# Statistics of the residual stream moved from VectorE to ScalarE in a gated cross-attention and quantised FFN block

**Profile.** One profiled execution on the slowest core, in us unless ns is written; L12 is line 12 of the kernel. 1 busy time (PEld: TensorE's weight loads), 2 busy tenths in 40 slices (PEclk: granted clock), 3 DMA queues, 4 the chain that ended last, 5 costly groups with the idle time before them and its releaser, 6 DMA issues.

```text
span 1161.7 us, 15477 instructions
## 1 busy us (share of the span) xinstructions
PE 1021.7 (88%) x4868; PEld 490.2 (42%) x4868; DVE 910.8 (78%) x1512; ACT 554.7 (48%) x889; POOL 142.2 (12%) x134
## 2 busy tenths in 40 slices
PE   2889998999599999999999999999200999999998
PEld 2545554555244444444444444444000344444443
DVE  6789898886788888886688889999999945555551
ACT  4353545434123333233499998766799512112220
POOL 2243556455100000000000000000000000000000
PEclk9989999999799999999999999999655999999999
DMA  9865858574856566665989993224898444444440
GB/s 257 261 136 109 218 100 207 116 177 100 190 163 185 185 199 197 182 199 203 237 275 295 300 293 155 112 90 162 189 366 294 181 153 171 165 151 156 151 175 36
DMA packets 203408, 217.68 MB, mean 187 GB/s; under 512 B 145379, under 2 KB 157795, under 8 KB 201315
## 3 DMA queue, kind: packets, MB, share of 16 engines
q1 hardware_dynamic: 201344, 216.57, 61.8%
q10 hardware_dynamic: 2018, 0.59, 0.2%
HBM read 105.98 MB, written 76.55 MB: 157 GB/s over the span
## 4 chain that ended last, share of the span: by engine, by line
PE 71%; DVE 12%; issue 9%; ACT 3%; POOL 2%; DMA 2%; ACTq 0%; POOLq 0%; DVEq 0%
PE bank L1247 43%; PE bank L1283 19%; PE bank L1299 3%; PE bank L1198 3%; PE bank L1169 2%; DVE arena L527 2%; DVE arena L383 1%; ACT arena L962 1%; PE bank L1184 1%; DMA arena<-in_L_xattn_kv_w 1%; POOL arena L1337 1%; DVE arena L507 1%; PE bank L1186 1%; DVE arena L542 1%; DVE arena L540 1%
## 5 line engine op out<-in xcount | busy, mean ns | idle before, releaser
L1247 PE MATMUL bank<-arena 128*128 x2304 | 497.5, 379 | 2.7 <-DMA arena<-arena 2.7
L1247 PEld LDWEIGHTS bank<-arena 128*128 128x128 f16 x2304 | 225.4, 98 | 274.7 <-issue 3.2
L1048 ACT ACTIVATE arena<-bank,arena 128x512 f32<-128x512 f32 x180 | 126.5, 703 | 194.2 <-PE bank L1247 190.8
L1283 PE MATMUL bank<-arena 128*128 128x512 f16 x1008 | 217.7, 379 | 0.0
L1283 PEld LDWEIGHTS bank<-arena 128*128 128x128 f16 x1008 | 98.6, 98 | 118.9
L1110 ACT ACTIVATE arena<-arena 128x1024 int16<-128x1024 f32 x42 | 48.2, 1149 | 160.7 <-DMA arena<-up_scratch 136.8
L857 DVE SCALAR_TENSOR_TENSOR arena<-arena 128x1024 int16<-128x1024 int16 x48 | 61.4, 1280 | 75.1 <-ACT arena L1110 74.7
L1198 PE MATMUL bank<-arena 128*128 128x512 f16 x384 | 90.8, 388 | 8.3 <-DMA arena<-arena 8.2
L1169 PE MATMUL bank<-arena 128*128 128x512 f16 x384 | 89.4, 384 | 7.1 <-DVE arena L527 3.3
L666 DVE TENSOR_REDUCE arena<-arena 128x1024 f32 (+1 forms) x48 | 58.4, 1216 | 40.8 <-ACT arena L1048 40.8
L1255 PE MATMUL bank<-arena 128*128 128x512 f16 x38 | 12.8, 514 | 87.7 <-DVE arena L840 80.7
(11 more groups left out here) (196 smaller groups left out, 1257.2 us busy)
## 6 DMA issues: line engine op xcount, KB each, us to landing
arena<-up_scratch SPq DMA_DIRECT2D x84, 512.0 KB, 5.0
gate_scratch<-arena SPq DMA_DIRECT2D x48, 512.0 KB, 2.7
arena<-gate_scratch SPq DMA_DIRECT2D x48, 512.0 KB, 5.1
up_scratch<-arena SPq DMA_DIRECT2D x48, 512.0 KB, 3.7
h_scratch<-arena SPq DMA_DIRECT2D x8, 1024.0 KB, 4.3
arena<-h_scratch SPq DMA_DIRECT2D x8, 1024.0 KB, 4.8
arena<-in_x SPq DMA_DIRECT2D x7, 1024.0 KB, 8.1
out<-arena SPq DMA_DIRECT2D x7, 1024.0 KB, 4.4
```

The lines of the kernel that those rows point to most:

```text
L1048: nc.scalar.activation(STG[:, k % 3, o % 2, :], banks[o % MM][:, :], ACT.Copy, scale=(u_undo if up else g_undo)[:, o:o + 1]).then_inc(stg_ ...
L1247: last = nc.tensor.matmul(banks[o % MM][:, :], W[:, o, a, k, :], XT[:, cx, x_part, k, :], start=i == 0, stop=i == 3 * KD - 1)
L1283: last = nc.tensor.matmul(banks[par * TPC + tt][:, :], part[:, par, o, tt * P:(tt + 1) * P], WD[:, o // KD, :, a, o % KD, :], start=i == 0 ...
```

**Old kernel.**

- time, median of 3: 1163.81 us
- the profiled execution's own time: 1163.87 us
- its span in the trace: 1161.7 us
- TensorE busy over the span: 1021.7 us (88%)
- VectorE busy: 910.8 us (78%)
- ScalarE busy: 554.7 us (48%)
- GpSimd busy: 142.2 us (12%)
- first and last residual start: 78.1 and 306.6 us

**Computes.**

```python
def act_qdq(x):                       # one scale over the whole tensor
    scale = jnp.maximum(jnp.max(jnp.abs(x)) / 32767.0, 1e-12)
    return jnp.clip(jnp.round(x / scale), -32768.0, 32767.0) * scale

x = x + jnp.tanh(g_xattn[0]) * xattn(_layernorm(x), ctx_1024, mask)   # 4 heads of 128, rope, softmax
n = act_qdq(_layernorm(x))                                            # mean, variance, largest |.|
up   = act_qdq(n @ lpbq_dequant(w_up).T)                              # 512 -> 1536
gate = act_qdq(n @ lpbq_dequant(w_gate).T)
gate = act_qdq(gate * fixed_qdq_u16(sigmoid(gate)))
x = x + jnp.tanh(g_ffn[0]) * (act_qdq(gate * up) @ lpbq_dequant(w_down).T)
```

**Modification.** The statistics of h are computed in another way. The residual's own instruction gives the row's sum by its accumulator. ScalarE then computes |sum - 512 h| with its absolute value (512 times the distance from the mean), and squares it with an accumulator, which gives the variance. VectorE takes one maximum of the distances in place of a bn_stats, a maximum, a minimum and a bn_aggr. The residual of tile m is taken in slot m+1, between the row maximum and the rope product, and the maximum of the distances is the last thing in the slot. The two rope products of a head (with the cosines and with the sines) become one instruction of twice the length that reads the bank twice. To make room for the distances, the buffer for the peak of w_down has one piece instead of two, so its twelve pieces are loaded one by one, one a slot; the store of h is issued two slots later. After the loop the variance comes from the squares, and the mean and the largest distances are scaled by 1/512.

```diff
-        QC = view(72 * KB, [2, NH, CHUNK], F32)
-        QS = view(88 * KB, [2, NH, CHUNK], F32)
+        QCS = view(72 * KB, [2, 2, NH, CHUNK], F32)
+        QC, QS = QCS[:, 0], QCS[:, 1]
...
-        M_RAW = view(200 * KB, [2, D], F32)
+        M_RAW = view(200 * KB, [D], F32)
+        DEV = view(202 * KB, [D], F32)
...
-                for buf, k in ((QC, 0), (QS, 1)):
-                    last = nc.vector.scalar_tensor_tensor(buf[:, par, n, :], banks[QB[h % 2]][:, :], q_undo,
-                                                          TAB[:, par, k, :], ALU.mult, ALU.mult)
-                last.then_inc(roped, 1)
+                nc.vector.scalar_tensor_tensor(QCS[:, :, par, n, :], banks[QB[h % 2]][:, :].unsqueeze(1).broadcast_to([P, 2, CHUNK]),
+                                               q_undo, TAB[:, par], ALU.mult, ALU.mult).then_inc(roped, 1)
...
                 nc.vector.scalar_tensor_tensor(H[:, m, :], banks[OB[m % 2]][:, :], o_gate, H[:, m, :],
-                                               ALU.mult, ALU.add).then_inc(h_ready, 1)
-
-            def statistics(m):
-
-                dve.wait_ge(h_ready, at(m))
-                posted(nc.vector.bn_stats(BN_H[:, m, :], H[:, m, :]))
-                nc.vector.tensor_reduce(hmax[:, m:m + 1], H[:, m, :], axis=AX.X, op=ALU.max)
-                nc.vector.tensor_reduce(hmin[:, m:m + 1], H[:, m, :], axis=AX.X, op=ALU.min).then_inc(h_stats, 1)
-                dve.wait_ge(steps, n_steps[0])
-                posted(nc.vector.bn_aggr(MV_H[:, m, :], BN_H[:, m, :]))
+                                               ALU.mult, ALU.add, accum_out=h_sum[:, m:m + 1]).then_inc(h_ready, 1)
+
+            def furthest(m):
+
+                dve.wait_ge(dev_ready, at(m))
+                nc.vector.tensor_reduce(h_top[:, m:m + 1], DEV, axis=AX.X, op=ALU.max).then_inc(h_stats, 1)
...
                 if m > 0:
-                    statistics(m - 1)
+                    residual(m - 1)
                 if m + HEAD_AHEAD < TILES:
                     rope(m + HEAD_AHEAD)
...
-                if m == M_FIRST + 3 * M_PIECES // 2 + 1:
+                if m == M_FIRST + M_PIECES + 1:
                     dve.wait_ge(w_summed, at(M_PIECES - 1))
                     step(nc.vector.tensor_reduce(w_row, M_SUM, axis=AX.X, op=ALU.max), "w_row")
-                residual(m)
-            statistics(TILES - 1)
+                if m > 0:
+                    furthest(m - 1)
+            residual(TILES - 1)
+            furthest(TILES - 1)
...
+            def deviations(m):
+
+                act.wait_ge(h_ready, at(m))
+                act.wait_ge(h_stats, at(m - 1))
+                act.wait_ge(squared, at(m - 1))
+                nc.scalar.activation(DEV, H[:, m, :], ACT.Abs, bias=h_sum[:, m:m + 1],
+                                     scale=-float(D)).then_inc(dev_ready, 1)
+                act.wait_ge(dev_ready, at(m))
+                nc.scalar.activation(SQUARES, DEV, ACT.Square, scale=1.0 / D,
+                                     accum_out=h_squares[:, m:m + 1]).then_inc(squared, 1)
...
-                j, e = divmod(m - M_FIRST, 3)
-                if 0 <= j < M_PIECES // 2 and e < 2:
-                    i = 2 * j + e
-                    act.wait_ge(ld_peak, (j + 1) * 16)
-                    nc.scalar.activation(M_RAW[:, i % 2, :], M_RAW[:, i % 2, :], ACT.Abs,
-                                         accum_out=M_SUM[:, i:i + 1]).then_inc(w_summed, 1)
+                if m > 0:
+                    deviations(m - 1)
+                if M_FIRST <= m < M_FIRST + M_PIECES:
+                    act.wait_ge(ld_peak, (m - M_FIRST + 1) * 16)
+                    nc.scalar.activation(M_RAW, M_RAW, ACT.Abs,
+                                         accum_out=M_SUM[:, m - M_FIRST:m - M_FIRST + 1]).then_inc(w_summed, 1)
                 for t in softmax_at(m):
                     probs_high(t)
+            deviations(TILES - 1)
             nc.scalar.activation(ca, ident[:, 0:BATCH], ACT.Sqrt)
             root_of("var_h", "root_var_h", rb, ra)
```

More of the change, by code:

```diff
@@ L132, in flamingo_kernel @@
         p_acc = small([UNITS])
+        SQUARES = small([D], BF16)
         V_RAW = view(184 * KB, [3, D], F32)
@@ L140, in flamingo_kernel @@
         BN_X = view(STATS, [TILES, 6], F32)
-        BN_H = view(STATS + 768, [TILES, 6], F32)
         st = [view(STATS + 1536 + 128 * i, [TILES], F32) for i in range(20)]
         MV_X = view(STATS + 1536, [TILES, 2], F32)
-        MV_H = view(STATS + 1536 + 256, [TILES, 2], F32)
-        r_x, nmr_x, ra, rb, rd, hmax, hmin, r_h, c_h = st[4:13]
-        mean_x, var_x, mean_h, var_h = MV_X[:, :, 0], MV_X[:, :, 1], MV_H[:, :, 0], MV_H[:, :, 1]
+        r_x, nmr_x, ra, rb, rd, h_top, mean_h, r_h, c_h = st[4:13]
+        h_sum, h_squares = st[2:4]
+        mean_x, var_x = MV_X[:, :, 0], MV_X[:, :, 1]
         W_BMAX, W_RECIP, W_BSCALE = (view(STATS + 4672 + 768 * i, [3, D // BLOCK], F32) for i in range(3))
@@ L185, in flamingo_kernel @@
         OW = view(194 * KB, [NH, D], F32)
-        VT = view(202 * KB, [BATCH, CTX], F32)
+        VT = view(184 * KB + 768, [BATCH, CTX], F32)
         a0 = STATS + 1536 + 2560 + 64
@@ L281, in flamingo_kernel @@
             "norm_ready", "prh_ready", "prl_ready", "attn_ready", "h_ready", "h_stats"))
+        dev_ready, squared = event("dev_ready"), event("squared")
         xi_ready, xh_ready, xl_ready = (event(n) for n in ("xi_ready", "xh_ready", "xl_ready"))
@@ L623, in _ @@
                     (gate_blocks, gate_scales, gate_ints)[i](g)
-                if m == M_FIRST + 3 * M_PIECES // 2 + 1:
+                if m == M_FIRST + M_PIECES + 1:
                     dve.wait_ge(w_summed, at(M_PIECES - 1))
                     step(nc.vector.tensor_reduce(w_row, M_SUM, axis=AX.X, op=ALU.max), "w_row")
-                residual(m)
-            statistics(TILES - 1)
-            dve.wait_ge(h_stats, at(TILES - 1))
[L632 to L637, removed]
+                if m > 0:
+                    furthest(m - 1)
+            residual(TILES - 1)
+            furthest(TILES - 1)
+            dve.wait_ge(squared, at(TILES - 1))
+            step(nc.vector.tensor_scalar(ra, h_squares, 1.0 / D, 1e-5, ALU.mult, ALU.add), "var_h")
+            dve.wait_ge(h_stats, at(TILES - 1))
+            posted(nc.vector.tensor_scalar(mean_h, h_sum, 1.0 / D, None, ALU.mult))
+            posted(nc.vector.tensor_scalar(h_top, h_top, 1.0 / D, None, ALU.mult))
             dve.wait_ge(asteps, AS["root_var_h"])
@@ L642, in _ @@
             step(nc.vector.scalar_tensor_tensor(r_h, rd, 1.5, r_h, ALU.add, ALU.mult))
-            step(nc.vector.tensor_tensor(hmax, hmax, r_h, ALU.mult))
-            step(nc.vector.tensor_reduce(x_row, hmax, axis=AX.X, op=ALU.max), "x_row")
+            step(nc.vector.tensor_tensor(h_top, h_top, r_h, ALU.mult))
+            step(nc.vector.tensor_reduce(x_row, h_top, axis=AX.X, op=ALU.max), "x_row")
             dve.wait_ge(peaks, PK["x"])
@@ L1455, in _ @@
             for m in range(TILES):
-                if m >= TPC and m % TPC == 0:
+                if m > TPC and m % TPC == 2:
                     c = m // TPC - 1
-                    sp.wait_ge(h_ready, at(m - 1))
+                    sp.wait_ge(h_ready, at(m - 3))
                     sp.dma_start(h_dram[c], H[:, c * TPC:(c + 1) * TPC, :]).then_inc(st_h, 16)
@@ L1466, in _ @@
                     sp.dma_start(W_RAW[1], gate_src[1]).then_inc(ld_w[1], 16)
-                i, e = divmod(m - M_FIRST + 2, 3)
-                if 0 <= i < M_PIECES // 2 and e == 0:
+                if M_FIRST - 1 <= m < M_FIRST - 1 + M_PIECES:
+                    i = m - M_FIRST + 1
                     sp.wait_ge(psteps, PS["vw13"])
-                    sp.wait_ge(w_summed, at(2 * i - 1))
-                    sp.dma_start(M_RAW.rearrange("p a d -> p (a d)"), flat_src[:, bass.ts(i, 2 * D)]).then_inc(ld_peak, 16)
+                    sp.wait_ge(w_summed, at(i - 1))
+                    sp.dma_start(M_RAW, flat_src[:, bass.ts(i, D)]).then_inc(ld_peak, 16)
                 if m + ROW_AHEAD < TILES:
@@ L1703, in peak_chunk @@
     return {0: CHUNKS - 1, CHUNKS - 1: 0}.get(i, i)
-ACT_EVENTS = {"w_summed", "whi_ready", "ghi_ready", "xn_ready", "xnh_ready", "exp_ready", "prh_ready", "stg_ready",
+ACT_EVENTS = {"w_summed", "dev_ready", "squared", "whi_ready", "ghi_ready", "xn_ready", "xnh_ready", "exp_ready", "prh_ready", "stg_ready",
               "gi_ready", "sig_ready", "sig2_ready", "ua_ready", "ga_ready", "ui_ready"}
```

**Forecast.** TensorE's idle time in the attention loop, some 16 us, was taken as all that an easier VectorE can win. 6 us won less 2 us for ScalarE gave 4 us less: 1159.5 us forecast, range 1152 to 1167.

**Outcome.** The edit hardly moved the run time (-0.28%).

The changed kernel takes 1162.25 us (median of 9), the kernel before on the same chips 1164.92 us: a ratio of 0.9972 (95% interval 0.9959 to 0.9985), 2.7 us less. The profiled execution's span is 1160.5 us against 1161.7; the one before (1163.87 us) was 1.0 us under its median, the changed one (1162.32 us) at it.

A forecast was written before the change was run, and what follows sets the result against it.

The forecast's parts named there:

- 6 us back before 225 us: Attention loop: of the 9 us that TensorE idles before 225 us, 6 return as VectorE gets room for its bursts.
- 1.7 us a tile off VectorE: Attention loop: statistics dropped, one maximum gained and rope products joined take about 1.7 us off each tile of some 7.4.
- 1.4 us a tile on ScalarE, 2 us net: Two added passes before probs_high, about 1.4 us a tile, mostly hidden; 2 us net charged for gate-weight and last tiles.
- the wait that the forecast named there, for the DMA: Last tiles: output waits 4.6 us for the DMA behind the chain that ScalarE's added passes enter.
- Nothing for the end of the stage: End of the stage: absolute value, square and root take about as long as the old statistics, so nothing is counted.
- the slower end: ScalarE's 1.4 us enter the chain in twelve gate tiles and the last six, 25 us: about 1172 us; slower had 0.15.
- faster by over 0.3%: Whole kernel: the outcome given most, chance 0.58, against 0.27 for within 0.3% and 0.15 for slower.

**Why the prediction was right, and which terms were off.**

**Main cause.** The change takes 42 us of work off VectorE (910.8 to 868.5 us) and puts the same 42 us on ScalarE (554.7 to 596.9). The relief was worth far more than was measured: with the old statistics cut to 16 of each row's 512 elements, so that VectorE was relieved by 46 us (864.8) and ScalarE got nothing, the kernel took 9.9 us less (1155.35 us, ratio 0.991), and the first gate product, which ends the stage, started 12.4 us sooner. The change won 2.7 us, 3.5 us at that mark. Most of what it gave back is the length of ScalarE's two new passes: with the change as it is, but those passes on 16 elements, the first gate product started 5.3 us sooner than with whole passes (313.01 against 318.30 us) and the ratio was 0.9935. That is 5.3 of the 9.0 us between the change and the free relief. Of the remaining 3.7 us, 1.0 was there at the first query behind output 0, ahead of any of the passes (77.26 us against 76.23), 1.2 lie between output 24 (of 32) and the last residual, and 1.2 behind the last residual, where a table load of 1.28 us stands on the path in the one and in ScalarE's idle time in the other.

**What the relief is worth: 6 us back before 225 us.** The forecast took the idle time of TensorE before 225 us, 9 us, and gave two thirds of it back. From 75 to 225 us TensorE idled for 4.9 us in the changed kernel against 9.1 before, 4.2 us less, and with the relief alone for 2.2. Output 24, at 266.6 us before, came 5.1 us sooner, and with the relief alone 9.5 us. The mechanism was right: the 4.6 us in which TensorE waited for the rope product vanished. What the forecast left out is the clock: of the 9.5 us some 1.7 is the granted clock, 0.75 from 80 to 84 us and 0.82 from 84 to 88 in the kernel before and 1.00 in both others (an estimate: 4 us times 0.25 and 0.18). The change lost 4.4 of the 9.5 us at one spot, from output 12 to output 13, where the kernel before had lost 3.3 us to the rope product.

**1.7 us a tile off VectorE.** It was 1.3 in the sum of busy time (42.3 us over 32 tiles). The forecast added recorded lengths, and these overlap by some 0.08 us: the joined product took 1.28 us, as forecast, but from start to start it saves 0.1 us (1.29 to 1.20) and not the 0.2 us of the lengths. With it alone the kernel reached a ratio of 0.9974, with everything but it 0.9982, and with both 0.9972: either part gives what the whole gives, within the intervals. The traces differ on the way: the whole change was 1.8 us ahead of the joined product alone at output 24 (261.50 against 263.34 us), and 0.2 us ahead at the last residual.

**1.4 us a tile on ScalarE, 2 us net.** The forecast priced a pass with an accumulator at 0.71 us and one without at 0.62. The absolute value, which has no accumulator, took 0.72 us, and the square 0.63, with 0.19 for the accumulator's read: 1.4 together, as forecast. The Trainium skill, in "ScalarE: Activation LUTs", section "What ACT_TABLE_LOAD costs", gives 280 ns + 0.833 ns an element for a pass whose bias is a pointer, an estimate of 0.71 us for 512; the trace agrees with 717 ns for the absolute value. The charge of 2 us for these passes was too small. In the last tiles the stretch from output 24 to the last residual grew from 40.0 to 41.2 us, and in the relieved kernel without the passes it is 38.7. But the wait that the forecast named there, for the DMA, did not grow (7.0 us before, 6.0 after, in the last two waits of each). New is one of 2.6 us for a residual, which stands on VectorE behind the wait for ScalarE's distances, and these behind ScalarE's wait of 3.7 us for GpSimd. What the forecast missed is a second way in: near 170 us the passes delayed ScalarE's sum of a piece of w_down, the DMA queue waited for that sum ahead of transposing a row that had been ready for 5.8 us, and TensorE waited 2.6 us and then ran twelve matmuls in 4.4 us instead of 2.75. That is the 4.4 us from output 12 to 13. With the row put ahead of the piece in the queue the wait was gone and the first gate product came 3.1 us sooner, but another output then waited 2.25 us for its probabilities, and the ratio was 0.9966. The change also cut the buffer for these pieces from two to one, so that each load waits for the sum of the piece before; no run kept two, so what that alone costs stays open.

**Nothing for the end of the stage.** From the last residual to the first gate product it is 15.1 us before and 15.6 after (306.6 to 321.76, 302.7 to 318.30): 0.4 us lost. The load of the table for the root, 1.28 us, now stands behind the last square and on the path; before, it lay in ScalarE's idle time (293.65 us, 13 us ahead of the last residual). The same page and section of the Trainium skill give about 1283 ns for the load, and the trace has 1.28 us. The Trainium skill also counts there a drain of about 1380 ns for a switch; here the next pass starts at 306.32 us, 0.01 us behind the load of 305.03, so no such delay is added.

**Where the slower end would have come from.** The forecast feared 1.4 us in the chain 18 times, and about 1172 us. That did not happen: the passes hid in most tiles, as TensorE kept its pace of 7.48 us a tile from output 13 (179.24 us) to output 24 (261.50). Its sum was also short of a term: 25 us less 6 gives 1183 us, and for the 11 us that buffers were to absorb it had no row. Putting the passes behind the high halves of the probabilities instead of ahead gave 0.9997: VectorE's wait for the distances grew from 40 to 61 us, and TensorE waited 7.6 us for residuals that stand behind it.

**The sum.** 6 less 2 was 4 us, and 1159.5 us was forecast from 1163.81, 4.3 us less; 2.7 us were measured. The time lay in the range and the direction was held. What was given most, faster by over 0.3%, is not shown: the measured 0.28% (0.15 to 0.41%) lies across that line. The step that was mis-sized most is the charge for ScalarE: 2 us forecast, 5.3 us measured by shortening the passes, and 9.0 us with all that came with the move. The relief was mis-sized the same way, 9.5 us up to output 24 and 12.4 to the end of the stage instead of 6. That the difference of the two came out near 4 us is in part luck: both terms were too small.

**What to carry to other kernels.**

Before moving work from a full engine to a half-empty one, measure the relief with the work cut short (16 elements instead of 512): it gave 9.9 us here, and so told that 7 of them were lost with the move, which ScalarE's busy share of 48% did not show. Work on an engine that is half idle is not free if its idle time is a wait inside a serial chain (here ScalarE for GpSimd and back), and a DMA queue that is issued in program order carries the delay to transfers that do not need that engine (here a row that had been ready for 5.8 us). When two parts of a change each give the whole gain, look in the traces for what each still waits for: from output 12 to 13 the joined product alone lost 4.5 us behind a wait for the rope product, and the whole change 4.4 us behind a row held in the queue.

**What the runs showed of the hardware that was not expected.**

A wait of 2.56 us on TensorE cost 4.4 us: in the 5.5 us from 172.5 us on the granted clock was 0.69, part of it at the lower of the two levels (1.2 GHz), while it was 1.00 ahead of that.

```profile
168.00:172.50 4.50, 2.10 (x10) 0.78 (x8) 4.05 (x8) 3.42 (x13) 2.87 (x3) 1.00 0.77 164
172.50:178.00 5.50, 5.34 (x18) 2.28 (x19) 1.59 (x3) 2.83 (x7) 2.61 (x3) 0.69 0.05 9
```

The accumulator of a VectorE product is nearly free: the residual's median went from 737 to 743 ns, with a read of 0.08 us recorded at its end. And ScalarE's passes on 16 elements still cost 303 and 216 ns, against 717 and 630 on 512.
